# Convolution stage: shifted rows in fewer transfers on two queues, encodings spread, encoded tokens by way of DRAM

### What does this kernel compute?

```python
h = einsum("bdl,de->ble", group_norm(x), W_enc) + b_enc    # 64 channels to 512
y = causal_conv(h, K) + D * h                              # K: 32 taps per channel
g = gelu(y) @ W_glu + b_glu                                # 512 to 1024
h = layernorm(h + g[..., :512] * sigmoid(g[..., 512:]))
x = x + h @ W_dec + b_dec                                  # 512 to 64
```

### What was edited?

`windows` becomes three larger transfers for each of the two buffers: those of `za` are issued by SyncE, those of `zb` by GpSimd. The encodings use two PSUM banks in turn and go to three places of pair 3c and one of pair 3c+1 instead of two and two in one pair. `again` is gone, with its bank: SyncE stores each encoded chunk (`zs`, after the bias) in a DRAM tensor `encoded` (`keep`), and ScalarE's queue fetches 128 x 512 of it one pair ahead (`fetch`); the sum is a `tensor_tensor` with the fetched tile in place of the `scalar_tensor_tensor` from PSUM, and the factor of the GLU scaling moves into the line that turns tanh into the gate. `u` needs one buffer only, and GpSimd's loads and stores of `xo` go item by item. A group of four chunks stores 4 MB (128 x 2,048 x 4 bytes each) and fetches as much. In `prepare` and `toeplitz` the order of the 32-row output blocks changes from `2 * r + kind` to `2 * kind + r`, which moves no work.

```diff
-    G, TP, EP, RP, D = bank[0:4], bank[4], bank[5], bank[6], bank[7]
+def conv(nc, i, w, bank, t_d, z_d):
+
+    G, TP, EP, D = bank[0:4], bank[4], bank[5:7], bank[7]
     NP = CH * NT
     K1 = Q + 1
-    WIN = 8 * 16
+    WIN = 3 * 16
...
-            xin=([C, L], F32), xo=([C, 2, BK], F32), u=([P, 2, GT], F16), zs=([P, GT], F32), zt=([P, GB, Q, K1], F32),
+            xin=([C, L], F32), xo=([C, 2, BK], F32), u=([P, GT], F16), zs=([P, GT], F32), zt=([P, GB, Q, K1], F32),
             za=([P, GB, Q, K1], F32), zb=([P, GB, Q, K1], F32), zo=([P, Q, NBLK], F32), y=([P, GT], F32),
             hi=([P, 2, CH, GT], F16), lo=([P, 2, CH, GT], F16), th=([P, 2, BK], F32), sv=([P, 2, BK], F32),
-            sq=([P, 2, BK], F32), dv=([P, L], F32), rm=([P, L], F32)))
+            sq=([P, 2, BK], F32), zr=([P, 2, BK], F32), dv=([P, L], F32), rm=([P, L], F32)))
...
         def copied(eng, G0, c, b):
-            after(eng, win[b][c], WIN * (G0 + 1))
+            for landed in (wa[b][c], wb[b][c]):
+                after(eng, landed, WIN * (G0 + 1))
+
+        def windows(eng, passed, z, own, landed, G0, c, b):
+            flat = lambda a, p, n: a[p:p + n, b, :, :].rearrange("p i k -> p (i k)")
+            hold(eng, passed, s.tr, 8 * G0 + 2 * c + b + 1)
+            if b == 0 and (not isinstance(G0, int) or G0 or c):
+                hold(eng, passed, s.tp_ps, NP * G0 + 4 * c)
+            for at, cnt, frm, lag in ((Q, C, own, 0), (0, Q, own, 1), (Q + C, Q, own + Q, 1)):
+                out, src = flat(z, at, cnt), flat(t.zt, frm, cnt)
+                eng.dma_start(out[:, lag:], src[:, 0:Q * K1 - lag]).then_inc(landed[b][c], 16)
...
-                def windows(G0, c, b):
-                    flat = lambda a, p: a[p:p + Q, b, :, :].rearrange("p i k -> p (i k)")
-                    hold(sp, s.sp_passed, s.tr, 8 * G0 + 2 * c + b + 1)
-                    if b == 0 and (not isinstance(G0, int) or G0 or c):
-                        hold(sp, s.sp_passed, s.tp_ps, NP * G0 + 4 * c)
-                    for dst, own in ((t.zb, 0), (t.za, Q)):
-                        for r in range(2):
-                            here, there = C * r + own, C * r + Q - own
-                            sp.dma_start(flat(dst, here), flat(t.zt, here)).then_inc(win[b][c], 16)
-                            sp.dma_start(flat(dst, there)[:, 1:], flat(t.zt, here)[:, :-1]).then_inc(win[b][c], 16)
-
-                def body(g, more):
+                def keep(G0, par, c, b):
+                    hold(sp, s.sp_passed, s.e_sb, NP * G0 + NT * c + 2 * b + 2)
+                    if c == 0 and b == 0 and (not isinstance(G0, int) or G0 >= 2):
+                        hold(sp, s.sp_passed, s.s_ready, NP * (G0 - 1))
+                    at = slice(L * b, L * b + L)
+                    sp.dma_start(z_d[par, c, :, at], t.zs[:, at]).then_inc(stash[b], 16)
+
+                def body(g, par, more):
+                    for c in range(CH):
+                        for b in range(GB):
+                            keep(g + 1, 1 - par, c, b)
+                            windows(sp, s.sp_passed, t.za, C, wa, g + 1, c, b)
                     if more:
                         load(g + 2, 0)
-                    for c in range(CH):
-                        for b in range(GB):
-                            windows(g + 1, c, b)
-                    if more:
                         load(g + 2, 1)
...
-                    after(pe, s.e_sb, NP * G0 + k)
-                    rhs = t.u[:, par, BK * n:BK * n + BK]
+                    after(pe, s.e_sb, NP * G0 + k - 1)
+                    rhs = t.u[:, BK * n:BK * n + BK]
                     c = k // NT
-                    pe.matmul(EP, w.enc_hi[:, P * c:P * c + P], rhs, start=True, stop=False)
-                    pe.matmul(EP, w.enc_lo[:, P * c:P * c + P], rhs, start=False, stop=True).then_inc(s.e_ps, 1)
-
-                def toeplitz(G0, k):
+                    pe.matmul(EP[n % 2], w.enc_hi[:, P * c:P * c + P], rhs, start=True, stop=False)
+                    pe.matmul(EP[n % 2], w.enc_lo[:, P * c:P * c + P], rhs, start=False, stop=True).then_inc(s.e_ps, 1)
...
+                def toeplitz(G0, par, k):
                     c, kk = k // 4, k % 4
                     if kk == 0:
                         for b in range(GB):
-                            hold(pe, s.passed, win[b][c], WIN * (G0 + 1))
+                            hold(pe, s.passed, wa[b][c], WIN * (G0 + 1))
+                            hold(pe, s.passed, wb[b][c], WIN * (G0 + 1))
...
-                def again(g, par, n):
-                    j, m = n // CH, n % CH
-                    after(pe, s.s_ready, NP * g + n)
-                    rhs = t.u[:, par, BK * j:BK * j + BK]
-                    pe.matmul(RP, w.enc_hi[:, P * m:P * m + P], rhs, start=True, stop=False)
-                    pe.matmul(RP, w.enc_lo[:, P * m:P * m + P], rhs, start=False, stop=True).then_inc(s.r_ps, 1)
...
-                        first, second = [], []
-                        if nxt and n % 3 == 0 and n < 12:
-                            first += [(encode, 4 * (n // 3)), (encode, 4 * (n // 3) + 1)]
-                            second += [(encode, 4 * (n // 3) + 2), (encode, 4 * (n // 3) + 3)]
-                        if nxt and n % 3 != 2 and n >= 3 and n < 15:
-                            k = 4 * (n // 3 - 1) + 2 * (n % 3)
-                            first.insert(1, (toeplitz, k))
-                            second.insert(1, (toeplitz, k + 1))
-
-                        def between(jobs):
-                            for f, k in jobs:
-                                if f is encode:
-                                    encode(g + 1, 1 - par, k)
-                                else:
-                                    toeplitz(g + 1, k)
+                        c, r = n // 3, n % 3
+
+                        def jobs(place):
+                            if not nxt:
+                                return
+                            e = 4 * c + place if r == 0 and c < CH else 4 * c + 3 if r == 1 and place == 0 and c < CH else None
+                            k = 4 * (c - 1) + 2 * r + place - 1 if r < 2 and 0 < c <= CH and place else None
+                            for f, x in ((toeplitz, k), (encode, e)) if place == 1 else ((encode, e), (toeplitz, k)):
+                                if x is not None:
+                                    f(g + 1, 1 - par, x)
+                        jobs(0)
                         if this:
                             glu(g, par, n, 1)
-                        between(first)
+                        jobs(1)
                         if this:
                             glu(g, par, n, 0)
-                        between(second)
+                        jobs(2)
                         if this:
-                            again(g, par, n)
...
+                        after(act, stash[n // 2], 16 * (CH * G0 + c))
+                    act.activation(t.zs[:, BK * n:BK * n + BK], EP[n % 2], ACT.Identity, scale=1.0 / SC, bias=w.benc[:, c:c + 1]).then_inc(s.e_sb, 1)
...
+                def fetch(g, par, n):
+                    j, m = n // CH, n % CH
+                    act.wait_ge(stash[j // 2], 16 * (CH * g + m + 1))
+                    act.dma_start(t.zr[:, n % 2, :], z_d[par, m, :, BK * j:BK * j + BK]).then_inc(zr_in[n % 2], 16)
...
+                        if this and n < NP - 1:
+                            fetch(g, par, n + 1)
+                        elif nxt:
+                            if n == NP - 1:
+                                fetch(g + 1, 1 - par, 0)
...
+                def exchange(g, e, after_item):
+
+                    for j in (2 * e, 2 * e + 1) if after_item else ():
+                        item, at = g * GB + e, BK * (j % 2)
+                        dst = t_d[item] if isinstance(item, int) else t_d[bass.ds(item, 1)].squeeze(0)
+                        hold(pool, s.pool_passed, s.t_ready, NT * g + j + 1)
+                        pool.dma_start(dst[:, at:at + BK], t.xo[:, j % 2, :]).then_inc(s.t_out, 16)
+                    if after_item:
+                        hold(pool, s.pool_passed, s.t_out, 16 * (NT * g + 2 * e + 2))
+                    nxt = g * GB + e + 1
+                    if isinstance(nxt, int) and nxt == B:
+                        return
+                    src = i.x[nxt] if isinstance(nxt, int) else i.x[bass.ds(nxt, 1)].squeeze(0)
+                    for k in range(2):
+                        pool.dma_start(t.xo[:, k, :], src[:, 16 * k:16 * k + 16, :].rearrange("c h w -> c (h w)")).then_inc(xo_in[k], 16)
+
+                def body(g, nxt):
+                    if nxt:
+                        for b in range(GB):
+                            windows(pool, s.pool_passed, t.zb, 0, wb, g + 1, 0, b)
+                    if not isinstance(g, int) or g > 0:
+                        exchange(g - 1, 1, True)
+                    if nxt:
+                        for c in range(1, CH):
```

(105 more changed lines are left out.)

### Where does the old version spend its time?

How to read it: one execution, slowest core, us unless ns; L and a number is a source line. 1 busy time by engine, 2 the same in 40 slices (tenths; PEclk the granted TensorE clock), 3 DMA queues, 4 the chain that set the end, 5 groups by cost and what they waited for, 6 DMA issues and landing times. The chain is left out here.

```text
span 4789.4 us, 115495 instructions
## 1 busy us (share of the span) xinstructions
PE 3730.1 (78%) x47614; PEld 1968.0 (41%) x47614; DVE 2553.0 (53%) x3415; ACT 1823.6 (38%) x3298; POOL 120.1 (3%) x185
## 2 busy tenths in 40 slices
PE   1499999999999999999965544499999997555554
PEld 0234444444444444444422444456666664222222
DVE  6355555555555555556526622288888885311111
ACT  0244444444444444444424100055454544333332
POOL 0000000000000000000002000000000000000000
PEclk9699999999999999999987555599999999755555
DMA  6432233332332233223205000000000000000000
GB/s 121 91 77 68 69 78 71 70 85 69 80 71 69 65 85 82 68 69 77 53 11 118 24 5 5 4 9 13 9 9 9 9 13 1 1 18 0 18 18 18
DMA packets 99364, 218.74 MB, mean 46 GB/s; under 512 B 42939, under 2 KB 51267, under 8 KB 98979
## 3 DMA queue, kind: packets, MB, share of 16 engines
q1 hardware_dynamic: 92003, 193.60, 18.1%
q0 software_dynamic: 6976, 19.29, 1.5%
HBM read 49.09 MB, written 25.37 MB: 16 GB/s over the span
## 5 line engine op out<-in xcount | busy, mean ns | idle before, releaser
L449 PE MATMUL ps<-conv_hi,cw_glu_hi 128*128 128x512 f16 x2048 | 783.6, 383 | 9.1 <-DVE conv_lo L665 5.3
L451 PE MATMUL ps<-conv_hi,cw_glu_lo 128*128 128x512 f16 x2048 | 779.9, 381 | 0.0
L450 PE MATMUL ps<-conv_lo,cw_glu_hi 128*128 128x512 f16 x2048 | 779.9, 381 | 0.0
L1683 PE MATMUL ps<-rn_yx,fw_vw 128*32 128x32 f32 x4096 | 331.4, 252 | 315.7 <-ACT rn_yx L1694 313.5
L675 DVE SCALAR_TENSOR_TENSOR conv_th<-ps,cw_bglu,conv_th 128x512 f32<-128x512 f32 x256 | 192.2, 751 | 549.8 <-PE ps L451 548.8
L434 PE MATMUL ps<-conv_zb,cw_toep 64*32 64x64 f32 x8192 | 287.6, 219 | 134.5 <-DMA conv_za<-conv_zt 128.4
L1683 PEld LDWEIGHTS ps<-rn_yx,fw_vw 128*32 128x32 f32 x4096 | 193.5, 141 | 453.6 <-ACT rn_yx L1694 451.2
L449 PEld LDWEIGHTS ps<-conv_hi,cw_glu_hi 128*128 128x128 f16 x2048 | 200.5, 98 | 434.9 <-issue 125.0
L1694 ACT ACTIVATE rn_yx<-ps 64x32 f32<-64x32 f32 x1024 | 195.6, 191 | 426.2 <-PE ps L1683 426.0
L434 PEld LDWEIGHTS ps<-conv_zb,cw_toep 64*32 64x32 f32 x8192 | 247.3, 107 | 245.8 <-issue 245.8
L538 ACT ACTIVATE conv_th<-ps,cw_bglu 128x512 f32<-128x512 f32 x256 | 175.4, 685 | 362.6 <-PE ps L451 362.6
(11 more groups left out here) (330 smaller groups left out, 6177.4 us busy)
## 6 DMA issues: line engine op xcount, KB each, us to landing
conv_zb<-conv_zt SPq DMA_DIRECT2D x256, 132.0 KB, 2.4
conv_za<-conv_zt SPq DMA_DIRECT2D x256, 132.0 KB, 2.4
conv_zb<-conv_zt SPq DMA_DIRECT2D x256, 131.9 KB, 2.4
conv_za<-conv_zt SPq DMA_DIRECT2D x256, 131.9 KB, 2.4
prep_xall<-in_x_dram SPq DMA_DIRECT2D x8, 1024.0 KB, 29.4
conv_xin<-in_x_dram SPq DMA_DIRECT2D x32, 256.0 KB, 3.5
conv_xo<-in_x_dram POOLq DMA_DIRECT2D x64, 128.0 KB, 2.6
conv_tokens<-conv_xo POOLq DMA_DIRECT2D x64, 128.0 KB, 2.4
```

The source lines that it names most:

```text
L449: pe.matmul(o, w.glu_hi[:, k, col], t.hi[:, par, k, tok], start=(k == 0), stop=False)
L450: pe.matmul(o, w.glu_hi[:, k, col], t.lo[:, par, k, tok], start=False, stop=False)
L451: mm = pe.matmul(o, w.glu_lo[:, k, col], t.hi[:, par, k, tok], start=False, stop=(k == CH - 1))
L1683: mm = pe.matmul(ps[k:k + Q, n % 8, 0:B], f.vw[:, k:k + Q], t.yx[:, n, :], start=True, stop=True)
```

### How fast was the old version?

| | us |
| --- | --- |
| median of 3 runs | 4795.27 (4793.19 to 4797.31) |
| profiled execution, device time | 4790.91 |
| its span in the trace | 4789.4 |
| TensorE busy (of the span) | 3730.1 |
| VectorE busy | 2553.0 |
| ScalarE busy | 1823.6 |
| TensorE busy, 250 to 2,400 us | 2035.76 of 2,150 |

### What was predicted before the run?

The prediction took TensorE to set the pace in the convolution stage, roughly 2,250 of 4,790 us. It summed -110 (second encoding), -29 (encoding bank) and +106 (shifted rows) to -33 us, taking 4760 us, range 4665 to 4850.

### Faster or slower?

The edit cost 2.1% of the run time.

The changed kernel takes 4894.66 us (median of 4 runs, 4883.06 to 4904.44) against 4794.23 us before: ratio 1.0209, 95% interval 1.0196 to 1.0223. The forecast was 4760 us, range 4665 to 4850.

The account below looks back on a forecast made before the run.

Parts of the forecast that it names:

- The second encoding off TensorE's path: Convolution stage: two 512-column matmuls per pair leave TensorE, 0.43 us for each of 256 pairs, 110 us saved.
- Two encoding banks: Convolution stage: two banks and spread encodings remove most of ScalarE's 3.6 us wait per two groups, 29 us over 16.
- The burst of copies of shifted rows: Between chunks' Toeplitz matmuls: stash and fetch add 3 to 4 us, stretch 13 to 15 us, TensorE's other work 10.2.
- The wait for shifted rows grows: TensorE in the convolution stage: wait rises from 5.4 to about 12 us per group, 106 us more over 16 groups.
- What a wait costs: TensorE's longer waits for shifted rows: entered in the sum as 106 us, with no term for the clock.
- The other side as it was named: Shifted-row bursts: each grows by 4 to 5 us, TensorE waits 12 us more per group, about 4850 us; slower 0.33.
- Two queues against one: Shifted-row issue: two queues start faster than one issuing sixteen transfers; if they overlap better, waits stay, time near 4670 us.
- Averages: DMA engines in the convolution stage: 32% busy, so the added traffic of 4.2 MB written and read back per group fits on average.

### Why was the prediction wrong?

The main cause of the measured 100 us: writing the encoded tokens to DRAM and reading them back puts about 1.2 MB more into each stretch in which shifted rows are copied, the waits of TensorE for these rows grow from 128 to 309 us in all, and behind nearly every one of the longer waits (57 of 60) the clock falls to half for some 5 us. With the transfers cut to 4 of 128 partitions and all else as changed, the kernel took 4606.22 us; whole it takes 4894.66. Of these 288 us about 103 are the clock: with sixteen matmuls put into each wait, their result overwritten and the traffic the same, it took 4791.97 us.

- **The second encoding off TensorE's path, 110 us: held.** A pair of the back without front work took 6.71 us before and 6.28 after, in the starts of its matmuls: 0.43 us less for each of 256 pairs. With the traffic cut, the kernel is 181 us faster than before. Some 131 of them are matmul time, 110 for the second encoding and 21 more that the forecast had no term for: a group without its waits and at full clock went from 133.2 to 125.0 us, 8.2 less and not 6.9, as the encodings and Toeplitz matmuls in their new places cost a little less. Another 29 us are shorter waits, nearly all of them for the encoding bank. Of the rest, 7 us lie ahead of the first GLU matmul, where the new form of the shifted rows alone also gave 8, and 14 behind the last decode, for which no run here shows a cause.
- **Two encoding banks, 29 us: held.** The wait for ScalarE to empty the bank was 26.3 us between 250 and 2400 us and is not in the waits after.
- **The burst of copies of shifted rows, 13 to 15 us with 10.2 us of other TensorE work in it: held, at its upper end.** Over 45 stretches from one chunk's Toeplitz matmuls to the next chunk's, the mean length was 14.8 us with 10.3 us of work, and 3.38 MB moved where it had been 2.18.
- **The wait for shifted rows grows by 6.6 us per group, 106 us in all: mis-sized.** It grew by 181 us. The forecast took about 3 us for each of four waits per group, the lower half of what its own burst length allowed; the mean of 60 waits was 4.4 us. Three things made it low. It counted 12.5 us for the stretch before, where the mean was 13.0. It put 3 to 4 us on the 0.78 to 1.04 MB that are stored and fetched in a burst, which at its own rate (175 GB/s at a share of 0.78, so 224 at a full share) is 3.5 to 4.6 us. And the wait of the first chunk of a group, whose rows are held up by the transposes and not by the buffer, grew from 0.4 to 4.0 us as well.
- **What a wait costs: the step that failed.** The sum priced each wait at its own length. The profile before had the granted clock at 1.00 in the stage, with waits of 2.7 us at most and four short stretches at half clock. In the changed kernel, after an idle 4.55 us the clock was 0.50 for 4.8 us of work, and 0.94 over the stage. The Trainium skill tells this under "TensorE: Matmul & The Clock Gate", section "HAM oscillation — how this bites in real kernels": a wait for a DMA can drop TensorE to the lower clock, so that each tile starts cold. By that rule, the trace agrees: the first matmuls after the wait start 0.43 us apart, against 0.22 us later. The lower clock is a term of 103 us, and it is enough to turn the sum: -110, -29, +106 and +103 give +70, where -33 was forecast. The wait term at its measured size turns it too: -110, -29 and +181 give +42.
- **The other side as it was named, 4850 us, because the DMA engines have no more to give, each burst grows by its full 4 to 5 us and TensorE waits 12 us more per group: the wait right, the way to it and the time not.** TensorE waited 11.3 us more per group, but a stretch grew by 1.8 us only, from 13.0 to 14.8; the rest is TensorE's own work in it, 1.0 us less, and the first chunk of each group. The engines did carry more: 308 GB/s from 1038 to 1045 us, where 220 GB/s had been the most in the burst looked at before. It was not enough for 1.2 MB more. The named time lacked the clock.
- **Two queues against one: right and undervalued.** Alone in the kernel before, the new form of the shifted rows (fewer, larger transfers on two queues) made it 1.2% faster (4724.26 against 4786.73 us); taken out of the changed kernel it cost 99 us more. The part of the change that the forecast saw as a small credit was a gain, and was hidden by the DRAM route.
- **Averages: the DMA engines were 32% busy and became 44% busy, and that said nothing.** With both stores of a chunk's encoded tokens issued ahead of the burst, the same bytes at 47% busy gave 4700.27 us, 1.8% faster than before. So the range of the forecast was within reach of this idea, but not of this order of transfers.

The four terms as measured, -110, -29, +181 and +103, give +145 us where +100 were measured. The traces place most of the difference of 45 us: 21 are the matmul time beyond the second encoding, 13 lie outside the stage (its first GLU matmul starts 2.5 us earlier, and what follows its last decode is 10.3 us shorter), and the spans of the two profiled executions differ by 106 us and not by 100. Why the part behind the stage is shorter was not settled.

### What carries over to other kernels?

Price a new transfer by the burst it falls into, and by what TensorE has to do in that stretch, never by the average share of the DMA engines; then look whether it can be issued just ahead of the burst, which may need only another order of one queue. Add up what TensorE still has to do there as well: work taken off TensorE inside such a stretch comes back as wait, as 1.0 of 11.2 us did here in each stretch. When a wait of TensorE grows past those that the kernel already has, look at the granted clock behind it, and put a term of its own into the sum. Split a change of several parts: here one part was worth 62 us alone and was hidden behind a loss.

### What did the runs show of the hardware?

- Adding work made the kernel faster: sixteen matmuls of 512 columns (3.5 us) in each wait brought the granted clock of the stage from 0.94 to 1.00 and the time down by 103 us. The traffic stayed as it was.
- Waits averaging 1.6 us (82.7 us in 51) came with a clock of 1.00, waits averaging 2.4 us (138.7 us in 57) with 0.98, waits averaging 4.4 us with 0.94, and waits averaging 5.6 us (305.5 us in 55) with 0.92. Of the waits over 0.5 us, 4 of 50, 28 of 59, 57 of 60 and 60 of 60 had a stretch at half clock behind them.
- With 2.8 MB in the stretch and 10.3 us of work, the stretch between two chunks' Toeplitz matmuls was as long with the stores moved ahead of it (12.8 us) as with the fetches cut (12.9 us); with 3.4 MB it was 14.8 us.
- The busy share of the DMA engines did not tell what they could still carry. It was full in both of these windows, the first before, with rows copied within SBUF alone, the second in the changed kernel, with loads and stores of DRAM mixed in, and the rate was 220 and 308 GB/s:

```profile
1032.00:1034.00 2.00, 2.00 (x15) 0.70 (x8) 0.83 (x2) 1.26 (x3) 0.00 (x0) 1.00 0.99 220
1038.00:1045.00 7.00, 7.00 (x37) 2.71 (x35) 6.74 (x6) 3.69 (x4) 0.74 (x2) 1.00 1.00 308
```

- Fewer, larger transfers of shifted rows on two queues landed later one by one (4.5 to 5.5 us against 2.4) and earlier as a set: the wait behind them fell from 82.7 to 21 us. The Trainium skill says under "DMA: Bandwidth & Descriptors", section "Issuing engines are not separate DMA queues", that transfers from several issuing engines run on the same 16 DMA engines and interleave, and that issuing on several saves only the time to initiate. The longer landings and the lengthening by fetches from ScalarE's queue agree with the first. The second is open: before, SyncE issued a transfer each 0.64 us, 10.4 us from the first to the last of sixteen, so that the time to initiate was about as long as the burst; no run here parts the two.
